# Decoder layer with routed experts: the experts joined to the loop's block, and the drain put in another order

## The edit

The experts' code moves from a block of its own into the block of the loop; all their record loads are issued by SyncE, which waits for the scatters. The loop ends two slots earlier and slots 13 to 15 are written out; in each of them ScalarE and GpSimd split four of the sixteen weight pieces, the other four in the drain, all low parts on GpSimd. The probabilities of the last tile are normalised by VectorE in three groups of heads, not by GpSimd as a whole. The routing has fewer instructions (the choice is taken from negated logits and no longer waits for the exponential; the expert's base is part of the running count). The scale and shift of the first LayerNorm are two VectorE instructions in place of one on VectorE and two on GpSimd. Fewer warming matmuls stand before the experts.

```diff
-            SPLIT = {T - 1: (5, 0), T: (2, 0), T + 1: (3, 2), T + 2: (2, 2)}
+            SHARE = {s: range(4 * (s - (T - 3)), 4 * (s - (T - 4))) for s in range(T - 3, T)}
+            REST = range(4 * 3, len(order))
...
-            LOOP = (5, T - 1)
+            LOOP = (5, T - 3)
...
             @block.sync
-                sp.wait_ge(Q["x2_out"], 16 * T)
+                sp.wait_ge(Q["scattered"], 16 * T)
+                for e in range(E):
+                    sp.dma_start(got[e][:], slots[e * CAP:(e + 1) * CAP, :]...).then_inc(rec_ld[e], 16)
...
             @block.tensor
                 z_turn(T - 1)
+                p2_turn(T - 2)
                 count(T - 4, T - 2)
-                keep_warm(16, 1)
                 sim(T - 1)
-                p2_turn(T - 2)
                 x2_turn(T - 3)
+                outp(T - 2, range(4))
                 logits(T - 3)
-                keep_warm(24, 3)
-                outp(T - 2, range(4))
+                outp(T - 2, range(4, 7))
                 p2_turn(T - 1)
+                outp(T - 2, range(7, NBLK))
+                outp(T - 1, range(2))
                 count(T - 3, T - 1)
-                outp(T - 2, range(4, NBLK))
-                outp(T - 1, range(NBLK))
+                outp(T - 1, range(2, 6))
                 x2_turn(T - 2)
+                outp(T - 1, range(6, NBLK))
                 logits(T - 2)
                 x2_turn(T - 1)
                 logits(T - 1)
                 count(T - 2, T)
                 count(T - 1, T)
-                keep_warm(40, 0)
...
+                keep_warm(30, 0)
+                pe.wait_ge(Q["scattered"], 16 * T)
+                keep_warm(20, 0)
-                keep_warm(72, 0)
                 turn(0)
                 turn(1)
...
             @block.vector
+                def centred(t):
+                    v.scalar_tensor_tensor(out=zn[:], in0=x1s[:], scalar=mv1[:, 0:1], in1=g1b[:], op0=ALU.subtract, op1=ALU.mult)
                 def zee(t):
-                    v.tensor_scalar(zn[:], x1s[:], mv1[:, 0:1], r1, ALU.subtract, ALU.mult)
+                    v.scalar_tensor_tensor(out=zn[:], in0=zn[:], scalar=r1, in1=b1b[:], op0=ALU.mult, op1=ALU.add)
...
+                def choose(t):
+                    v.scalar_tensor_tensor(out=w8, in0=neg_lg, scalar=mn3, in1=desc[:], op0=ALU.is_le, op1=ALU.mult)
+                    v.tensor_reduce(wm, w8, AX, ALU.max)
+                    v.tensor_scalar(oh[:], w8, wm, None, ALU.is_equal)
...
+                def norm_last(g):
+                    v.reciprocal(rs2[:, h], ss2[:, h])
+                    v.tensor_tensor(p3[:, h, 0:P], p3[:, h, 0:P], r3d.broadcast_to([P, n, P]), ALU.mult)
+                    v.tensor_tensor(p2r[:, h, :], p3[:, h, P:M], r3d.broadcast_to([P, n, REM]), ALU.mult)
```

More of the change, by code:

```diff
@@ L648, in build @@
             w_hi = sem(ph, "w_hi")
-            w_pool = sem(ph, "w_pool")
-            SPLIT = {T - 1: (5, 0), T: (2, 0), T + 1: (3, 2), T + 2: (2, 2)}
+            w_lo = sem(ph, "w_lo")
             order = [(e, n) for e in range(E) for n in range(2)]
[L653 to L657, removed]
+            SHARE = {s: range(4 * (s - (T - 3)), 4 * (s - (T - 4))) for s in range(T - 3, T)}
+            REST = range(4 * 3, len(order))
             (P2z, P2rz), _ = lay(XT_AT + 4 * KB * S, [("P2_last", [P, HM], F32), ("P2r_last", [P, H, REM], F32)])
@@ L686, in piece, with steps, here, w_of @@
                 return W[n, part, e // (E // 2)][:, e % (E // 2), :]
+            things = [("nm", [P, E, 2], F32), ("b1c", [P, E * KB], F32)]
+            for j in range(2):
+                things += [(f"xg{j}", [P, 2, D], F32), (f"dTh{j}", [P, KB, CAP], F32R), (f"dTl{j}", [P, KB, CAP], F32R),
+                           (f"hf{j}", [P, KB, CAP], F32), (f"hTh{j}", [P, KB, CAP], F32R), (f"hTl{j}", [P, KB, CAP], F32R),
+                           (f"res{j}", [P, 2, D], F32)]
+            (nm, b1c, *by_parity), _ = lay(TEMP, things)
+            xg, dTh, dTl, hf, hTh, hTl, res = zip(by_parity[:7], by_parity[7:])
+            got = []
+            for half in range(2):
+                made, _ = lay(VW_AT + 4 * D * NBLK * (2 * half + 1), [(f"rec{e}", [P, 2, REC], F32) for e in range(4 * half, 4 * half + 4)])
+                got += made
+            rec_ld = [sem(ph, f"rec_ld{e}") for e in range(E)]
+            token_out = [sem(ph, f"token_out{j}") for j in range(2)]
+            names = "b1_mm b1_done nm_done xg0_done xg_done xt_mm dt_hi dt_lo h_mm hf_done ht_hi ht_lo o_mm t_done res_done".split()
+            R = {n: sem(ph, "e_" + n) for n in names}
+            def steps(slot):
+                for s in range(E + 1):
+                    slot(s)
+            def here(e):
+                return 0 <= e < E
+            def w_of(n, e):
+                return [W[n, part, e // (E // 2)][:, e % (E // 2), :] for part in range(2)]
             block = ph.enter_context(nc.Block())
@@ L713, in slots_of @@
                     slot(s + 1, 0)
-                slot(LOOP[1], 1)
+                for s in range(LOOP[1], T):
+                    slot(s, s % 2)
             def pairs(t):
@@ L748, in _ @@
                 rows_out(T - 1)
-                sp.wait_ge(Q["x2_out"], 16 * T)
+                sp.wait_ge(Q["scattered"], 16 * T)
+                for e in range(E):
+                    sp.dma_start(got[e][:], slots[e * CAP:(e + 1) * CAP, :].rearrange("(i p) c -> p i c", p=P)).then_inc(rec_ld[e], 16)
             @block.tensor
@@ L787, in p2_turn @@
                     for n in range(NBLK):
-                        if n % 4 == 0:
+                        if isinstance(t, int) and t == T - 1:
+                            if n in (0, 3, 6):
+                                pe.wait_ge(Q["p2z_done"], 2 * (n // 3) + 2)
+                        elif n % 4 == 0:
                             pe.wait_ge(Q["p2_done"], 3 * t + n // 4 + 1)
@@ L966, in _, with first @@
                 count(T - 1, T)
-                keep_warm(40, 0)
+                def first(e):
+                    j = e % 2
+                    wh, wl = w_of(0, e)
+                    pe.wait_ge(R["dt_lo"], e + 1)
+                    pe.wait_ge(w_hi, 2 * e + 1)
+                    pe.wait_ge(w_lo, 2 * e + 1)
+                    if e >= 2:
+                        pe.wait_ge(R["hf_done"], e - 1)
+                    for f in range(KB):
+                        for k in range(KB):
+                            c = slice(k * D + f * P, k * D + (f + 1) * P)
+                            last = product(ps[:, 2 + j, f * CAP:(f + 1) * CAP], (wh[:, c], wl[:, c]),
+                                           (dTh[j][:, k, :], dTl[j][:, k, :]), k == 0, k == KB - 1)
+                    last.then_inc(R["h_mm"], 1)
@@ new lines, in turn @@
+                def turn(e):
+                    j = e % 2
+                    if e < 2:
+                        pe.wait_ge(R["xg0_done"], 2 * e + 2)
+                    else:
+                        pe.wait_ge(R["xg_done"], 2 * e - 2)
+                    if e >= 2:
+                        pe.wait_ge(R["dt_lo"], e - 1)
+                    for k in range(KB):
+                        for i in range(2):
+                            o = k * CAP + i * P
+                            last = nc.tensor.transpose(ps[:, j, o:o + P], xg[j][:, i, k * P:(k + 1) * P], ident[:])
+                    last.then_inc(R["xt_mm"], 1)
@@ new lines, in second @@
+                def second(e):
+                    j = e % 2
+                    wh, wl = w_of(1, e)
+                    pe.wait_ge(R["ht_lo"], e + 1)
+                    pe.wait_ge(w_hi, 2 * e + 2)
+                    pe.wait_ge(w_lo, 2 * e + 2)
+                    if e >= 2:
+                        pe.wait_ge(R["t_done"], 2 * e - 2)
+                    for i in range(2):
+                        for f in range(KB):
+                            c, w = slice(i * P, (i + 1) * P), slice(f * D, (f + 1) * D)
+                            last = product(ps[:, 4 + 2 * i + j, 0:D], (hTh[j][:, f, c], hTl[j][:, f, c]), (wh[:, w], wl[:, w]),
+                                           f == 0, f == KB - 1)
+                        last.then_inc(R["o_mm"], 1)
@@ new lines, in expert @@
+                def expert(s):
+                    if here(s):
+                        first(s)
+                    if here(s + 2):
+                        turn(s + 2)
+                    if here(s - 1):
+                        second(s - 1)
+                pe.wait_ge(b1_ld, 16)
+                nc.tensor.transpose(ps[:, 6, 0:E * KB], b1rows[:], ident[0:E * KB, 0:E * KB]).then_inc(R["b1_mm"], 1)
+                keep_warm(30, 0)
+                pe.wait_ge(Q["scattered"], 16 * T)
+                keep_warm(20, 0)
@@ L969, in _ @@
+                turn(0)
+                turn(1)
+                steps(expert)
             @block.scalar
@@ L1022, in g_hi, with weights_hi @@
                     last.then_inc(Q["g_hi"], 1)
[L1024 to L1029, removed]
```

(158 more changed lines are left out.)

253 lines of the change are left out of this document (67 added, 186 removed).

## The computation

```python
x = x + attention(layernorm(x))                    # x: (2, 1024, 256), one head
x = x + cross_attention(layernorm(x)*g1+b1, ctx)   # 8 heads, 154 context rows per batch
# the experts: layernorm, 8 experts, 256 places each, a token goes to its best one
logits = ln(x) @ Wr + br
probs  = softmax(logits); gate = max(probs); idx = argmax(probs)
mask   = one_hot(idx, 8)
pos    = cumsum(mask, axis=0) * mask               # counted over all 2048 tokens
mask   = mask * (pos < 256)                        # later tokens get no expert
h  = relu(expert_in @ W1[e] + b1[e]); eo = h @ W2[e] + b2[e]
out = x + gate * eo                                # back to each token's row
```

## The kernel as it stood

| what | value |
|---|---|
| time, median of 3 runs | 388.73 us (387.29 to 389.49) |
| profiled execution: its time, its span | 391.58 us, 389.7 us |
| mean granted TensorE clock | 0.973 |
| TensorE busy | 354.2 us (91%) |
| VectorE busy | 278.2 us (71%) |
| ScalarE busy | 194.0 us (50%) |
| GpSimd busy | 179.7 us (46%) |

### One profiled run, no edit

The page is one execution under the profiler, slowest core; times in us unless marked ns, Lnnn a source line. Parts: engine busy times, 40 slices in busy tenths (PEclk is TensorE's granted clock), DMA queues, the critical chain, the costliest instruction groups (busy, mean ns, idle before and its releaser), DMA issues. The chain is left out here.

```text
span 389.7 us, 8736 instructions
## 1 busy us (share of the span) xinstructions
PE 354.2 (91%) x2701; PEld 332.4 (85%) x2701; DVE 278.2 (71%) x842; ACT 194.0 (50%) x594; POOL 179.7 (46%) x228
## 2 busy tenths in 40 slices
PE   6598897898999999999999999999999988378991
PEld 5597786797999999999999999999999988378991
DVE  4997994556478686786867869678686669714884
ACT  2564772445454363643635436364353857107950
POOL 2659760034507245162451724516255896420465
PEclk9898999999999999999999999999999999869998
DMA  7914201000000000000000039200000000024111
GB/s 185 362 40 149 73 2 42 2 1 2 2 13 16 14 15 15 27 14 13 14 13 26 15 106 362 111 24 5 13 5 16 18 6 15 31 84 146 48 64 40
DMA packets 19096, 20.94 MB, mean 54 GB/s; under 512 B 2698, under 2 KB 17453, under 8 KB 18943
## 3 DMA queue, kind: packets, MB, share of 16 engines
q1 hardware_dynamic: 16447, 16.64, 13.4%
q0 software_dynamic: 1536, 2.90, 2.2%
q10 hardware_dynamic: 1088, 1.07, 0.8%
HBM read 13.48 MB, written 8.45 MB: 56 GB/s over the span
## 5 line engine op out<-in xcount | busy, mean ns | idle before, releaser
L989 ACT ACTIVATE P<-ps,sm 128x154 f32<-128x154 f32 x120 | 44.7, 402 | 29.9 <-DVE sm L1211 29.9
L1095 POOL TENSOR_TENSOR sm<-sm,mhalf 128x1 f32<-128x1 f32 x16 | 8.8, 553 | 108.6 <-DVE sm L1249 108.6
L1012 ACT ACTIVATE Pr<-ps,sm 128x1024 f32<-128x1024 f32 x16 | 17.9, 1116 | 59.2 <-DVE sm L1282 59.2
L754 PE MATMUL ps<-VWh,P2Th 128*128 (+3 forms) x150 | 43.2, 288 | 0.0
L754 PE MATMUL ps<-VWh,P2Tl 128*128 (+3 forms) x150 | 42.5, 283 | 0.0
L754 PE MATMUL ps<-VWl,P2Th 128*128 (+3 forms) x150 | 42.3, 282 | 0.0
L754 PE MATMUL ps<-Vh,PTh 128*128 (+1 forms) x128 | 37.4, 292 | 1.0 <-DVE PTl L1171 1.0
L754 PE MATMUL ps<-Vh,PTl 128*128 (+1 forms) x128 | 36.2, 283 | 0.0
L754 PE MATMUL ps<-Vl,PTh 128*128 (+1 forms) x128 | 36.2, 282 | 0.0
L754 PE MATMUL ps<-KWh,xnTh 128*128 (+2 forms) x96 | 34.8, 363 | 0.2 <-DVE xnTl L1306 0.2
L1225 DVE SCALAR_TENSOR_TENSOR x1s<-ps,sm,xr 128x256 f32<-128x256 f32 x16 | 7.7, 484 | 36.7 <-PE ps L754 36.7
(11 more groups left out here) (256 smaller groups left out, 1201.5 us busy)
## 6 DMA issues: line engine op xcount, KB each, us to landing
slots<-init SPq DMA_DIRECT2D x16, 130.0 KB, 2.5
xr<-in_x SPq DMA_DIRECT2D x4, 512.0 KB, 9.1
W1raw<-in_L_ffn_W SPq DMA_DIRECT2D x2, 1024.0 KB, 8.9
W2raw<-in_L_ffn_W SPq DMA_DIRECT2D x2, 1024.0 KB, 11.0
out_rows<-rec SPq DMA_DIRECT2D x14, 128.0 KB, 1.7
rec<-slots SPq DMA_DIRECT2D x4, 260.0 KB, 5.4
rec<-slots ACTq DMA_DIRECT2D x4, 260.0 KB, 5.8
wkv<-in_L_xattn_Wkv SPq DMA_DIRECT2D x2, 512.0 KB, 7.9
```

Of the source, the lines that this page charges most:

```text
L754: return nc.tensor.matmul(o, a, b, start=first, stop=last)
L989: last = a(p2_of(t)[0][:, n * M:(n + 1) * M], bank(5 + g)[:, o:o + M], ACT.Exp, bias=nb2[:, n:n + 1], scale=1.0, accum_out=ss2[:, n:n + 1])
L1012: a(Pr[:], BIG[:, o:o + S], ACT.Exp, bias=nb, scale=1.0, accum_out=ssum).then_inc(Q["p_done"], 1)
L1095: g.tensor_tensor(r1, v1, mhalf[:, 0:1], ALU.pow).then_inc(Q["r1_done"], 1)
```

## Expected

TensorE was taken to bound the sixteen slots, with gains in the drain and the step into the experts: 6 + 3 + 1 + 2 - 2.5 - 1 = 8.5 us won, predicting 380.2 us, range 375.5 to 385.5 us.

## Timing with the edit

Run time went up by 2.1%.

The changed kernel takes 396.68 us (median of four runs, 396.07 to 397.56) beside 388.88 us for the kernel before in the same comparison: the ratio is 1.0207, 95% interval 1.0174 to 1.0239. The forecast was 380.2 us; the kernel became 7.8 us slower instead of faster. The profiled execution of the changed kernel spans 395.3 us, that of the kernel before 389.7 us. These differ by 5.6 us only, since the profiled execution of the kernel before (391.58 us) was longer than its timed runs.

The account below looks back on a forecast made before the run.

Parts of the forecast that it names:

- The step that failed: Sixteen slots, up to 306 us: TensorE, busy without a gap, bounds them; moving affine and twelve weight splits should change little.
- a starved TensorE: Slots 13 to 15: TensorE starves, clock stays low through half the expert matmuls; some 12 us lost, near 391 us; slower 0.04.
- weight splits that slow VectorE there: Slots 13 to 15: GpSimd's weight splits may slow VectorE, costing 1 us.
- 3 us less: Drain, last tile's residual to its last slot index: 5.5 to 6 us of work when nothing else stands between, 3 us won.
- Without the block's end: Step into the experts: record loads follow the last scatter without a block's end, about 1 us less.
- with fewer warming matmuls: Before the first expert's transposes: 72 warming matmuls held them although VectorE's input was ready; 2 us can go.
- The largest term: Drain: splits gone from VectorE, probabilities scaled by group, second last tile projected earlier; last residual about 6 us earlier.
- a first expert at 1.2 GHz: First expert: only 20 warming matmuls before the wait for records, so it may run at 1.2 GHz, costing some 2.5 us.

## Looking back

### Why the prediction was wrong

**The main cause.** Moving the scale and shift (the affine) of the first LayerNorm from GpSimd to VectorE made every slot longer, from 16.28 to 17.38 us, 14.0 us over the slots. GpSimd, freed of two instructions, began the scaling of the cross-attention's probabilities, 2.04 us in two instructions, right after its power (the reciprocal standard deviation), at the same time as VectorE chose the expert and applied the affine. The last step of the choice and the second of the affine took 0.94 and 1.34 us where they take 0.23 and 0.48 us with GpSimd idle. The maximum of the scores stands behind them on VectorE, so the exponential and the next transposes on TensorE came late, and TensorE stood still for about 1 us per slot. With the affine given back to GpSimd and all the rest of the change kept, the kernel took 384.2 us in place of 396.7, with slots of 16.25 us. With the affine's move put alone into the kernel before, it took 407.0 us, 18 more. With GpSimd only made to wait with its scaling, every instruction as changed, it took 387.1 us. So the overlap, and not the added work, does most of the harm: this wait brings 9.6 of the 12.5 us that giving the affine back brings. For the 0.37 us by which its slot was still longer, that run's trace shows a third VectorE instruction under the scaling, 0.97 us in place of 0.16; no run parted this from the added work.

**The step that failed** was the first: TensorE is busy without a gap up to 306 us, so it bounds the slots, and moving the affine should change little there. The sum had no term for the affine. TensorE was in fact busy for all of the 120 us from 150 to 270 us before the change, and for 112.5 of them after. A full TensorE says that nothing ends later than it at present; it does not say by how much. Three kernels show how much. With the maximum of the scores 0.7 us later behind the residual than before (one wait added on GpSimd) the slot grew by 0.37 us; with 1.52 us (the change) by 1.10; with 1.60 us (the affine alone) by 1.26. So 0.3 to 0.4 us was free, and what came beyond it was paid. The forecast named a starved TensorE as the way to a slower kernel, but put it into slots 13 to 15, and took 1 us off for weight splits that slow VectorE there. It is in most of the slots (the affine was stretched in 13 of 16) and comes from the scaling. Slots 13 to 15 cost nothing by themselves: with the affine given back and the splits still in them they took 47.7 us together, before the change 47.8 us.

Rows that could have warned were in the trace before. VectorE took 1.78 us for a weight split beside GpSimd, 0.68 us for another of the same size without it. In the slots themselves the choice took 0.53 us beside GpSimd's affine, and behind the maximum a running sum of 8 elements took 0.76 us beside the scaling (0.23 and 0.15 us without). The forecast read the first row as a cost of the splits, and did not ask which GpSimd work a lighter GpSimd would bring forward, and onto what.

The Trainium skill, SBUF — State Buffer, section "Who interferes with whom", says that VectorE's second port pair is shared with GpSimd, that a VectorE instruction with two SBUF inputs contends with a GpSimd instruction that reads SBUF, and that the later of the two blocks until the other is through. The trace agrees: with the scaling held back, VectorE's product of one element ended at 152.84 us and GpSimd's first scaling at 152.8 us. By the same section reductions never contend; the maximum kept its 1.21 us under a scaling. The stretched step of the choice reads one tensor and one value per partition; whether that counts as two inputs no run here shows.

**What of the drain came true.** From the last tile's residual to its slot index (its token's place in the table) the forecast wanted 3 us less; it was 2.9 (8.97 to 6.08 us). Without the block's end and with fewer warming matmuls it wanted 1 + 2 us less to the first expert's transposes; it was 3.8 (10.81 to 7.05 us). The largest term was oversized: the last residual was to come 6 us earlier and came, counted from the last exponential of the scores, 2.3 us earlier. There the same collision sits once more: VectorE's scaling of three heads of the last tile took 2.92 us beside two GpSimd weight splits, 0.56 us without them, 2.36 us on the way to the last tile's output. No run took this one away, so its share in the 3.7 us that are missing here is not measured. The forecast had left those splits out of the sum, since they had gone from VectorE.

**The clock cost about what was estimated; the joined block has a price that was not.** From the first expert's first matmul to the end the changed kernel took 3.8 us more (38.3 against 34.55 us), where the forecast took off 2.5 us, for a first expert at 1.2 GHz. The granted clock was 0.50, 1.2 GHz, from 342 to 352 us, where TensorE was busy for 2.76 of 6 and 3.65 of 4 us. It was 1.00 from 353 to 355 us, where TensorE was nearly idle, and 0.50 again from 356 to 359 us, under the first expert's matmuls. The first expert's first output scatter came 10.8 us after its first matmul, before 8.6 us at a clock of 1.00: 2.2 us of the 3.8. No run with more warming matmuls was made, so the share of the clock is read from the trace only.

Another 1.3 us lies behind the last scatter's issue, 4.5 us to the end against 3.15. The traces show where: in the DRAIN that GpSimd runs at the end of a block. The kernel before has one of 1.38 us between its blocks and one of 1.35 us at its end; the changed kernel has a single one, at its end, of 2.68 us, and so have all three other profiles with the joined block. So the end of a block that was taken out ahead of the experts came back behind them, and the forecast counted only the gain of 1 us. Why one takes as long as the two together is not shown.

So the sum was 8.5 us won; the drain and the experts gave 5.1 (2.3 + 2.9 + 3.8 - 3.8, rounded), and the slots, for which only 1 us had been taken off, took 14.0. With the affine given back the rest of the change was worth 4.9 us in the measured times.

### What to carry to other kernels

Taking work off an engine moves all its later work forward, so ask what starts earlier and beside which instructions of the engine that it can hold up; here 1.5 us of lighter GpSimd work cost 1.1 us in each slot. When the busiest engine shows 100%, measure the slack of the chains that feed it before adding to them: here it was 0.3 to 0.4 us of 16.3. Where an overlap of VectorE and GpSimd can't be avoided, let it fall on VectorE instructions like those that kept their times here, a sum of one PSUM and one SBUF input (0.41 us) and reductions (the maximum, 1.21 us), and keep the instruction that others wait for ahead of it.

### What the runs showed of the hardware that was not expected

The smallest instructions suffer as much as large ones. A VectorE product of one element per partition, both inputs in SBUF, went from 0.16 to 0.97 us while a GpSimd multiply of 512 elements per partition was under way (in the run where GpSimd's scaling was held back); a reciprocal, an 8-element reduction and the maximum read from PSUM kept their times beside GpSimd multiplies (0.15, 0.14 and 1.21 us). The delay does not show up as idle time: it lies in the blocked instruction's own duration, so VectorE's busy time over the whole span rose from 278.2 to 286.9 us with ten instructions fewer, and in the slots of the changed kernel no wait ahead of the blocked instructions names GpSimd.

One VectorE instruction can wait out two GpSimd instructions in a row. The last tile's scaling of three heads was recorded from 330.41 to 333.33 us, 2.92 us in place of 0.56. It began beside the first of GpSimd's two weight splits (from 330.39 us) and 1.2 us ahead of the second (331.63 to 332.91 us), and yet it ended behind both. So a record that begins earlier does not tell which of the two goes first.

GpSimd is slowed too: its power of one element per partition took 712 ns on average after the change and 553 ns before it, with VectorE's new affine instruction now running beside it; with the affine given back it took 561 ns.
